# A gated cross-attention and mixture-of-experts block: the second expert bias added by VectorE from a broadcast copy

## The edit

The matmul with `sel` and `b2p` goes, and with it `sel`, the parts of b2 and what GpSimd did to make them. A transfer brings all of b2 to every partition (512 KB into `b2_all`), issued behind the first w1 load. In each job VectorE reads the expert's number as well and, once `up(q)` is done, adds msc times b2 of that expert to the residual rows, ahead of its addition of the product.

```diff
-            sp.wait_ge(gwz, 2)
+            sp.wait_ge(gwz, 1)
...
-            sp.dma_start(b2_rows[0:3 * E, :], b2.rearrange("(a e) d -> a e d", a=1).to_broadcast([3, E, D])).then_inc(b2_in, 16)
...
             sp.dma_start(w1c[:, 0, :], w1[0]).then_inc(w1_in[0], 16)
+            sp.dma_start(b2_all[:, :, :], b2.rearrange("(a e) d -> a e d", a=1).to_broadcast([P, E, D])).then_inc(b2_in, 16)
...
-                pool.wait_ge(b2_in, 16)
-                split_bias(b2c, b2_rows[:, :], b2s[:, 0, :], b2u[:, :], b2t[:, :], b2s[:, 1, :], b2p[:, :])
...
-            pool.tensor_copy(sel[:, :, :], sels[:, :].unsqueeze(2).to_broadcast([P, H, P])).then_inc(sel_ok, 1)
...
-            dve.memset(b2_rows[:, :], 0.0).then_inc(gwz, 1)
...
                 g = dve.value_load(gq[0:1, q:q + 1], min_val=0, max_val=NT - 1)
-                dve.wait_ge(y_ps, q + 1)
+                e = dve.value_load(eq[0:1, q:q + 1], min_val=0, max_val=E - 1)
+                dve.wait_ge(b2_in, 16)
+                dve.wait_ge(h_ps, q + 1)
                 if q >= 1:
                     dve.wait_ge(yo_ok, q)
+                acc = xg[:, :, :].rearrange("p g d -> p (g d)")[:, bass.ds(g * (2 * D), D)]
+                dve.scalar_tensor_tensor(out=acc, in0=b2_all[:, :, :].rearrange("p e d -> p (e d)")[:, bass.ds(e * D, D)], scalar=msc[:, q:q + 1],
+                                         in1=acc, op0=ALU.mult, op1=ALU.add).then_inc(bias_ok, 1)
+                dve.wait_ge(y_ps, q + 1)
+                dve.wait_ge(bias_ok, q + 1)
...
-                pe.matmul(bank[4 + q % 2][:, 0:D], sel[:, :, :].rearrange("p h s -> p (h s)")[:, bass.ds(ep_q, P)], b2p[:, :],
-                          start=True, stop=False)
                 for j in range(FJ):
                     pe.wait_ge(hT_ok, FJ * q + j + 1)
                     t = pe.matmul(bank[4 + q % 2][:, 0:D], hT[:, q % 2, j, :], w2_sb[:, bass.ds(ep_q * FJ + D * j, D)],
-                                  start=False, stop=(j == FJ - 1))
+                                  start=(j == 0), stop=(j == FJ - 1))
...
-            pe.wait_ge(b2c, 6)
-            pe.wait_ge(sel_ok, 1)
```

More of the change, by code:

```diff
@@ L79, in gated_block @@
         b1_rows = sb("b1_rows", [E * FJ, P])
-        b2_rows = sb("b2_rows", [P, D])
+        b2_all = sb("b2_all", [P, E, D])
         w2_sb = sb("w2_sb", [P, E * F])
@@ L87, in gated_block @@
         sels = sb("sels", [P, H])
-        sel = sb("sel", [P, H, P], BF16)
         sel0 = sb("sel0", [P, H, P], BF16)
@@ L106, in gated_block @@
         sbp = sb("sbp", [P, E], BF16)
-        b2s = sb("b2s", [P, 2, D], BF16)
-        b2t = sb("b2t", [P, D])
-        b2u = sb("b2u", [P, D])
         sb_s = sb("sb_s", [P, 1])
-        b2p = sb("b2p", [P, D], BF16)
         sg = sb("sg", [P, 2])
@@ L219, in gated_block @@
         pl_out = sem("pl_out"); xg_in = [sem(f"xg_in{i}") for i in range(NT)]; y_out = sem("y_out")
-        pool_c = sem("pool_c"); dve_c = sem("dve_c"); sel0_ok = sem("sel0_ok"); sel_ok = sem("sel_ok"); below_ok = sem("below_ok")
+        pool_c = sem("pool_c"); dve_c = sem("dve_c"); sel0_ok = sem("sel0_ok"); below_ok = sem("below_ok")
         rm_ok = sem("rm_ok"); rm_pool = sem("rm_pool"); nb_ok = sem("nb_ok"); mk_ok = sem("mk_ok"); xa_ok = sem("xa_ok")
-        km_ok = [sem(f"km_ok{b}") for b in range(B)]; ekm_ok = sem("ekm_ok"); b2c = sem("b2c")
+        km_ok = [sem(f"km_ok{b}") for b in range(B)]; ekm_ok = sem("ekm_ok")
         rm_in = [sem(f"rm_in{b}") for b in range(B)]; sbk = sem("sbk"); kj_ok = sem("kj_ok"); bd_ok = sem("bd_ok"); cf_ok = sem("cf_ok"); cv_ok = sem("cv_ok"); gwz = sem("gwz"); sg_ok = sem("sg_ok")
@@ L245, in gated_block @@
         xs_ps = sem("xs_ps"); xs_ok = sem("xs_ok"); h_ps = sem("h_ps")
-        hT_ok = sem("hT_ok"); y_ps = sem("y_ps"); yo_ok = sem("yo_ok")
+        hT_ok = sem("hT_ok"); y_ps = sem("y_ps"); bias_ok = sem("bias_ok"); yo_ok = sem("yo_ok")
         (C_ID0, C_ID, C_PI, C_DIAG0, C_DIAG, C_SEL0, C_SELT, C_SELA, C_SEL, C_MASK0, C_MASK, C_VZ, C_VONE,
```

## The computation

```python
# cut to what matters; r is the row after the first block
xn = layernorm(r)                                    # (1024, 128)
p  = softmax(xn @ switch_w + switch_b)               # 8 experts
e  = argmax(p)
y  = gelu(xn @ w1[e] + b1[e]) @ w2[e] + b2[e]        # 128 -> 512 -> 128
out = r + tanh(g_ffn) * p[e] * y
```

## Where the time went without the edit

| what | us |
|---|---|
| median of 3 runs (lowest to highest) | 112.14 (111.18 to 113.3) |
| the profiled execution's own time | 111.9 |
| its span in the trace | 110.1 |
| TensorE busy, of the span | 89.6 (81%) |
| VectorE busy | 59.3 (54%) |
| ScalarE busy | 56.1 (51%) |
| GpSimd busy | 45.6 (41%) |
| TensorE busy in the stretch 90 to 104.5 (late jobs) | 14.50 of 14.50, granted clock 1.00 |
| VectorE busy in the same stretch | 2.47 |
| TensorE busy in the stretch 38 to 44 (first block) | 5.14 of 6.00, granted clock 1.00 |
| GpSimd busy in the same stretch | 5.60 |

### Its profile

How to read it: one execution, slowest core, us unless ns; L and a number is a source line. 1 busy time by engine, 2 the same in 40 slices (tenths; PEclk the granted TensorE clock), 3 DMA queues, 4 the chain that set the end, 5 groups by cost and what they waited for, 6 DMA issues and landing times.

```text
span 110.1 us, 2633 instructions
## 1 busy us (share of the span) xinstructions
PE 89.6 (81%) x739; PEld 67.8 (62%) x741; DVE 59.3 (54%) x227; ACT 56.1 (51%) x184; POOL 45.6 (41%) x93
## 2 busy tenths in 40 slices
PE   4959996699999879999704776937999999999920
PEld 4948674455464445546503575236899999999920
DVE  5666489356478967974899267816333222121120
ACT  3185863987775854691324250004466465564700
POOL 5805400079988998032000005677700000463651
PEclk9999999999999999999996555599999999999999
DMA  0961000005990000202002200088863544551010
GB/s 8 230 176 28 0 6 3 2 4 145 372 344 8 0 0 0 95 6 95 0 0 98 95 0 0 5 252 258 248 195 114 160 119 113 195 130 48 24 48 24
DMA packets 8286, 10.05 MB, mean 91 GB/s; under 512 B 1641, under 2 KB 4945, under 8 KB 8273
## 3 DMA queue, kind: packets, MB, share of 16 engines
q1 hardware_dynamic: 7345, 8.31, 24.9%
q0 software_dynamic: 640, 1.57, 4.6%
q10 hardware_dynamic: 288, 0.00, 0.1%
HBM read 8.30 MB, written 1.57 MB: 90 GB/s over the span
## 4 chain that ended last, share of the span: by engine, by line
PE 40%; POOL 22%; issue 15%; DVE 8%; DMA 7%; ACT 3%; POOLq 1%; ACTq 0%; DVEq 0%
PE bank L1209 12%; PE duo L1197 9%; PE bank L1197 4%; DMA xg<-payload,idx 4%; DMA gate<-in_g_ffn_dram 4%; PE duo L999 2%; PE bank L1086 2%; POOL rm L429 2%; POOL qm L354 2%; POOL km L353 2%; POOL vaug L343 2%; PE bank L1037 2%; POOL pl L436 1%; POOL rv L442 1%; POOL ek L359 1%
## 5 line engine op out<-in xcount | busy, mean ns | idle before, releaser
L512 ACT ACTIVATE dmat<-bank,atok 128x128 f32<-128x128 f32 x64 | 18.3, 370 | 7.6 <-PE bank L1017 6.0
L591 ACT ACTIVATE hT<-duo,b1T 128x128 f32<-128x128 f32 x40 | 11.5, 369 | 17.3 <-PE duo L1197 17.2
L1209 PE MATMUL bank<-w_sb,hT 128*128 (+1 forms) x120 | 16.7, 283 | 0.0
L453 POOL DMA_INDIRECT out_dram<-xg,idx x8 | 7.9, 984 | 20.0 <-DVE xg L936 19.7
L687 DVE TENSOR_TENSOR ct<-duo,dmat 128x512 f32<-128x512 f32 x16 | 11.0, 690 | 7.7 <-ACT dmat L512 4.0
L936 DVE SCALAR_TENSOR_TENSOR xg<-bank,msc,xg 128x128 f32 x15 | 5.3, 351 | 18.1 <-PE bank L1209 18.1
L1209 PEld LDWEIGHTS bank<-w_sb,hT 128*128 128x128 f32 x120 | 14.6, 192 | 0.3
L999 PE MATMUL duo<-qm,km 64*128 64x256 f32 x64 | 11.2, 428 | 0.3 <-DVE ct L687 0.3
L1197 PE MATMUL duo<-xsT,w1c 128*128 (+1 forms) x80 | 10.8, 277 | 0.5 <-DVE xsT L900 0.5
L947 PE MATMUL bank<-identf 128*128 128x128 f32 x48 | 9.3, 362 | 1.6 <-POOL identf L308 1.6
L1197 PEld LDWEIGHTS duo<-xsT,w1c 128*128 128x128 f32 x80 | 9.7, 192 | 0.8 <-issue 0.7
(11 more groups left out here) (239 smaller groups left out, 175.1 us busy)
## 6 DMA issues: line engine op xcount, KB each, us to landing
w1c<-in_L_ffn_w_dram SPq DMA_DIRECT2D x15, 256.0 KB, 2.9
payload<-pl SPq DMA_DIRECT2D x4, 256.0 KB, 2.1
x_sb<-in_x_dram SPq DMA_DIRECT2D x2, 256.0 KB, 4.4
c_sb<-in_ctx_dram SPq DMA_DIRECT2D x2, 256.0 KB, 5.1
xg<-payload,idx POOLq DMA_INDIRECT x8, 3.9
out_dram<-xg,idx POOLq DMA_INDIRECT x8, 2.2
rm<-hat SPq DMA_DIRECT2D x6, 2.0 KB
lnsr<-in_L_xattn_ln_scale_dram SPq DMA_DIRECT2D x1, 64.0 KB, 2.9
```

The costliest lines, as they stand in the source:

```text
L453: pool.indirect_dma_start(out_rows, bass.IndirectOffsetOnAxis(ap=idx[:, g:g + 1], axis=0), xg[:, g, 0:D], None, bounds_check=B * S - 1, oo ...
L512: act.activation(dmat[:, u % 3, P * i:P * (i + 1)], bank[2 + u % 2][:, P * i:P * (i + 1)], ACT.Exp, bias=atok[:, n % 2, at:at + 1]).then_i ...
L591: act.activation(hT[:, q % 2, j, :], bank[q % 3][:, P * j:P * (j + 1)], ACT.Gelu_apprx_tanh, bias=b1T[:, bass.ds(e * FJ + j, 1)]).then_inc ...
L1209: t = pe.matmul(bank[4 + q % 2][:, 0:D], hT[:, q % 2, j, :], w2_sb[:, bass.ds(ep_q * FJ + D * j, D)], start=False, stop=(j == FJ - 1))
```

## A guess before measuring

The prediction took TensorE to be the limit where the fifteen jobs run. Savings of 1.6 us there and 0.85 us in the first block made 2.5 us off 112.14, so 109.6 us, with 8 chances in 10 for 108.2 to 111.2.

## Timing with the edit

The edit cost 5.5% of the run time.

The changed kernel takes 117.43 us (median of 5 runs, 116.92 to 121.84) against 112.97 us for the kernel before (median of 5, 111.18 to 113.35): a ratio of 1.055, with a 95% interval of 1.049 to 1.062. It is slower by 4.5 us by the medians, where a gain of 2.5 us was forecast.

What follows compares the result with a forecast made beforehand.

Steps and rivals of the forecast that it cites:

- The added work lies in VectorE's wait of 0.82 us and costs nothing: In the jobs, VectorE's added operation, like the existing one of 0.35 us, fits its wait for TensorE at no cost.
- The strongest way to a slower kernel: Seven early jobs: VectorE's row copy delayed 0.7 us each, adding 4.9 us, 114.5 us; chance of over 2% slower 0.08.
- TensorE saves 0.11 us a job, 1.6 us in all: In the fifteen jobs on TensorE, dropping the bias pass saves 0.11 us each, 1.6 us together.
- GpSimd's shorter list saves 0.85 us: First block: without the b2 split and sel copy, TensorE's waits of 0.59 and 0.26 us for GpSimd go, 0.85 us.
- The 512 KB transfer of b2 costs nothing: The load of b2 lands more than 30 us before the first job, so it should cost nothing.

## Looking back

### Why the prediction was wrong

**The main cause: VectorE's string of steps, lengthened by a register read, became longer than TensorE's job.** Each job now needs the expert's number in a register of VectorE (about 0.67 us with its register steps) besides the added operation (0.35 us). The read of the tile's number, which was there before, is partly hidden: it runs beside the addition of the product (0.31 us beside 0.35), and only its register steps stand behind. The read of the expert's number follows on those steps and has nothing to hide behind. Two additions, the unhidden part of two reads and the hand-offs come to 1.96 to 1.99 us a job, and in the six early jobs that also copy rows mostly to 2.0 to 2.15 us, where TensorE needs 1.8 to 2.0. With the addition kept but always on the first expert's row, so without the read, 13 jobs took 24.04 us, against 26.69 in the changed kernel and 24.37 before; its two runs at a mean clock of 0.94 took 111.28 and 111.42 us. With the read kept and unused they took 26.36 us and the kernel 117.67. With the read put into the kernel before, where VectorE waited 1.54 us for TensorE in a late job, nothing changed (ratio 1.001). With filler operations in place of the read (a string of 2.02 us), 13 jobs took 26.76 us and the kernel was 3.5% slower than before (2.5 to 4.5%). Of the 2.3 us that the changed kernel loses in the 13 jobs, 1.8 lie in the last eight, in which no rows are copied, and 1.0 of them in the very last.

Step by step:

- *The added work lies in VectorE's wait of 0.82 us and costs nothing.* This is the step that failed. It priced the operation, 0.35 us, which is indeed free, and left out of this sum the read of the expert's number that the diff put in front of it (0.67 us). The waiting was also not all slack, for it contained the register steps of the tile's number, 0.5 us by the gap that is left between the additions when no expert's number is read. Early jobs: 2.0 us less 0.35 of addition and 0.29 of row copy is 1.36 us, less 0.5 leaves 0.86. Late jobs: 1.89 less 0.35 is 1.54, less 0.5 leaves 1.04, and 0.1 less once TensorE is quicker. What was added is 0.35 and 0.67, so 1.02 us and a hand-off.
- *The strongest way to a slower kernel: the expert's number, the operation and the hand-off delay the row copies of seven early jobs by 0.7 us each, 4.9 us more.* It had the right agent and the wrong place, and one job too many: six jobs copy rows, which makes 4.2 us. The row copies didn't set the pace. The string itself did, in the late jobs as well, and at the end: the last product used to follow the one before it by 1.01 us, for TensorE has no product with w1 to do there, and now follows by 1.98. It should have been more than a chance of 8 in 100.
- *TensorE saves 0.11 us a job, 1.6 us in all.* The pass is gone, and in some late jobs the step fell from 1.90 to 1.80 us, but over the 13 steps only 0.2 to 0.4 us came (24.37 before; 24.14, 24.16, 24.04 and 23.94 in the four kernels without this pass and with a short string). In the other jobs the weight loads of the second product (w2) wait 0.17 to 0.28 us for "issue", with no releaser shown, so the slot was in part time in which something else got ready. What, no run here separates.
- *GpSimd's shorter list saves 0.85 us.* The size was nearly right, 1.1 us, when nothing moved onto something else: so it was when GpSimd's two copies of a mask (rm) were held until VectorE had added its tiles. As the change stands, the copies start 2.8 us earlier and hold two operations of VectorE (tmp) to 1.1 us each instead of 0.35. At full clock this costs 1.6 us, and the stretch of the first block behind it takes 0.5 us more than before. In the changed kernel's own trace it took 18.52 us instead of 15.10, for the clock was at half for 6.8 us of it. The Trainium skill, GPSIMD Engine Reference, § 1 Specifications, says that GpSimd shares its SBUF interfaces with VectorE and contends with VectorE instructions that have two SBUF inputs. The traces agree: tmp has two (hh and g1r) and took 1.12 to 1.15 us beside a copy and 0.35 us without one, while with the copies held back the scores' multiplication (ct, one input from PSUM) ran beside the same copy in its usual 0.69 us.
- *The 512 KB transfer of b2 costs nothing.* Right: with it in place, but without the addition and with GpSimd's list as before, the kernel took 112.3 us, no more than the 113.1 of the kernel before beside it.

What stays open is part of the size. The traces show 2.3 us more in the 13 steps and, at full clock, 0.5 us in the first block, and the medians differ by 4.5 us. One pair of traces sizes the string at like clocks. The changed kernel with GpSimd's old work put back, and the kernel before with the read added, had the half clock in the same places: from 8.9, 56.6 and 73.7 us in the one, from 9.1, 56.8 and 73.9 us in the other, each time for equally long. From the first product to the last they took 29.0 and 26.9 us, and their spans are 114.6 and 112.3 us. So the string is worth 2.1 to 2.3 us, about what the 13 steps show. The remainder of the 4.5 us is then to be looked for in the first block and in how long the clock is at half: around the start of the jobs that was from 58.4 to 72.1 us in the trace of the kernel before, and from 59.5 to 86.8 in that of the changed kernel, but the traces don't say why. The half clock in the first block is one candidate: four of the six traces in which the copies ran beside tmp had it, none of the five others, but as two of the six kept the full clock, the link isn't shown. Nor is it shown whether the read itself lowers the clock. None of 13 runs of kernels that had both the read and the addition reached a mean clock above 0.908, where 14 of 28 runs of the kernel before, made beside them, did; with the filler operations, also a long string, five of six runs were at 0.907 to 0.923. That kernel was 3.5% slower than the one before, the changed kernel 5.5%, with different chips and clocks.

### What to carry to other kernels

Price work on an engine by its whole string, register reads included: from the end of one operation to the start of the next as the chain of waits shows it, not by the operations' busy time, and compare it with the pace of the engine that limits. An index that has to be read into a register can cost more than the arithmetic that it serves (0.67 against 0.35 us here); the work that needs it belongs, if it can, on an engine with more slack (not tried here), and the room that a profile shows as a wait has to be cut by the reads that already hide in it. And when work goes from an ordered list, look at what the items behind it will then meet.

### What the runs showed of the hardware

- Reading one number into a register of VectorE took 0.30 to 0.56 us (median 0.31) and a register step of 0.18 us behind it. The first read behind an addition ran beside it (109.80 to 110.11 us, the addition 109.77 to 110.12) and left only its register steps on the chain of waits; the second began when the steps of the first had ended, at 110.42, and stood there in full. The Trainium skill, DMA: Bandwidth & Descriptors, § Latency and other measured facts, gives about 600 ns as the floor of a `tensor_load`. Here the load's own row is half that, and read and register steps with their gaps are 0.67 us.
- A GpSimd copy of 127x1024 bf16 (1.04 us) held a VectorE operation with two SBUF inputs for as long as it ran: 1.12 to 1.15 us instead of 0.35, in each of the six traces in which they met, and in none of the five in which they didn't. Of the two copies the first kept its 1.04 us and the second took 1.10.
- Taking one of 17 passes from a job shortened it by the pass in some jobs and by nothing in others.
- The same kernel's executions differed by 5 us with the granted clock (110.5 us at a mean of 0.92, 115.5 us at 0.85), more than the whole effect under study, and the mean clock doesn't fix the time either: at 0.906 to 0.909 the spans of the kernel before went from 108.7 to 114.0 us. Comparing stretches at clock 1.00 told kernels apart that the medians of four runs could not.
